# Layer-norm scale spread by two DMA transfers from ScalarE's queue, in place of diagonal matmuls, in a fused three-layer convolution block

## The chip, the cores and the metric

The kernel runs on one core of one Trainium2 chip. The time is the device time of one execution in microseconds (us); the kernel before takes 2544.49 us, the median of three runs (2544.07 to 2546.32).

## What is computed

The input is `x`, 16 images of 768 channels and 32 x 32 points, float32. Layer 0 and layer 1 are, cut to what matters:

```python
def _layernorm(x, gamma, beta):                       # over the 768 channels of a point
    mu = jnp.mean(x, axis=-1, keepdims=True)
    var = jnp.mean(jnp.square(x - mu), axis=-1, keepdims=True)
    return (x - mu) * jax.lax.rsqrt(var + EPS) * gamma + beta
...
h = jnp.einsum('bhwc,oc->bhwo', _gn(x), W1) + b1      # _gn: group norm, 32 groups
h = gelu(_layernorm(h, g1, beta1))
h = jnp.einsum('bhwc,oc->bhwo', h, W2) + b2
h = gelu(_layernorm(h, g2, beta2))
x = x + jnp.einsum('bhwc,oc->bhwo', h, W3) + b3
...
x_se = _gn(x).mean(axis=(2, 3)) @ W.T + b             # layer 1: one gate per image and channel
x = x + _gn(x) * hardsigmoid(x_se)
```

## The kernel before

Channels lie on the 128 partitions in six planes (`T = 6`), a tile is 512 points of an image (`TOK`), and an image has two tiles. For each image the program runs six phases `k = 0..5`: the three products, each on two tiles. A phase on TensorE (`phase`, L402) has 36 steps, each one 128 x 128 block of the weights against 512 columns. Each step is three float32r matmuls (L413 to L415), since operands are split in a high and a low part (`a_hi`, `a_lo`, `w_hi`, `w_lo`). So a phase has 108 large matmuls. Outputs 0 to 2 are finished at steps 16 to 18, outputs 3 to 5 at steps 34 to 36.

The order on every engine is written out by hand, and semaphores tie the engines. In phases 1 to 4 the layer norm of the product of the phase before (`q = k - 1`) runs beside the matmuls:

- ScalarE reads each finished output from PSUM (`take`: L471 into `t_ring`, L484 its square), GpSimd adds up the squares in `sqsum` (L544). Weights and biases are centred at the start, so the mean is zero.
- At step 13 TensorE sums `sqsum` over the partitions with four matmuls of one column (`ln_sum`, L361; each runs as two passes in the trace), into four columns of `small`.
- VectorE makes the variance (`ln_var`, L678), GpSimd raises it to -0.5 (`ln_rstd`, L548), 128 partitions x 4 numbers, one number for each of 512 points.
- Each partition needs all 512 numbers. VectorE splits them in two parts and multiplies an identity with them (`ln_diag`, L683, L685, L689 twice); after steps 21 and 23 TensorE multiplies the diagonals with a matrix of ones (`ln_broadcast`, L371), into a PSUM bank `bc`.
- VectorE multiplies the planes by `bc` in two halves (`normalise`, L700), ScalarE applies GELU (`gelu`, L490), and VectorE makes the two parts of the next phase's operand (`split`, L712 and L714). Half 0 of the operand for phase k+1 can be written from step 27 on, half 1 only when phase k is over. TensorE waits for half 0 before a phase, and for half 1 at its tenth step.

SyncE's queue issues all transfers: the next image's statistics input `xs` (L224) and operand (L232), the layer-1 weights `lw` (L244), the stores of the image before (L256), and, in phase 3, the two loads of the image itself into `x_sb` (L237), once those stores have landed. Once per image `spread_means` (L247) stores 128 x 6 numbers to memory and reads them back into all partitions.

Of the kernel before, what the change touches and what calls it, by code (L numbers as in the profile page):

```python
# [48 lines left out]

AT_LN_SUM, AT_LN_BC = 13, (21, 23)  # L50
AT_YG1, AT_YG2 = 20, 26
# [36 lines left out]
def program(nc, x, W1, b1, g1, beta1, W2, b2, g2, beta2, W3, b3, LW, Lb, out):  # L88
    x_v = x.rearrange("b (p t) h w -> b p t (h w)", p=P)
    out_v = out.rearrange("b (p t) h w -> b p t (h w)", p=P)  # L90
    m_dram = nc.dram_tensor("m_dram", (C,), F32, kind="Internal").ap()

    ctx = ExitStack()
    with ctx:
# [10 lines left out]
        small = psum("small", [P, 512])  # L105
        bc = psum("bc", [P, TOK])

# [10 lines left out]
        sq = sb("sq", [P, 2, TOK])  # L118
        diag = sb("diag", [P, 2, BLK, P], F32R)
        ident = sb("ident", [P, P])  # L120
# [16 lines left out]
        se = scal[:, 40:64].rearrange("p (w t) -> p w t", w=4)  # L137
        lnr_hi = sb("lnr_hi", [P, BLK], F32R)
        lnr_lo = sb("lnr_lo", [P, BLK], F32R)

# [30 lines left out]
        rstd_ready = sem("rstd_ready")  # L171
        rhi_ready = sem("rhi_ready")
        rlo_ready = sem("rlo_ready")
        diag_ready = sem("diag_ready")
        bc_ready = sem("bc_ready")
        t_ready = sem("t_ready")
# [14 lines left out]
        def at(im, per_image, k):  # L191
            return im.i * per_image + k
# [133 lines left out]
        def _(pe):  # L326
# [30 lines left out]
            def ln_sum(im, q):  # L357
                use_small(small_no(im, f"ln{q}"))
                pe.wait_ge(sq_used, at(im, (T - 1) * NLN, (T - 1) * (q + 1)))
                for b in range(BLK):  # L360
                    mm = nc.tensor.matmul(small[:, b:b + 1], sqsum[:, b * P:(b + 1) * P], ones[:, 0:1],  # L361
                                          start=True, stop=True)
                mm.then_inc(small_ready, 1)

            def ln_broadcast(im, q, part):
                if part == 0:
                    n = at(im, 2 * NLN, 2 * q)
                    if not (isinstance(n, int) and n == 0):
                        pe.wait_ge(t_ready, n)
                pe.wait_ge(diag_ready, at(im, 2 * NLN, 2 * q + part + 1))  # L370
                mm = nc.tensor.matmul(bc[:], ones_r[:], diag[:, part, :, :].rearrange("p a b -> p (a b)"),  # L371
                                      start=(part == 0), stop=(part == 1))
                if part == 1:
                    mm.then_inc(bc_ready, 1)

            def extras(im, k, s):
                if 1 <= k <= NLN:
                    if s == AT_LN_SUM:
                        ln_sum(im, k - 1)
                    if s in AT_LN_BC:  # L380
                        ln_broadcast(im, k - 1, AT_LN_BC.index(s))
                if im.kind != "first" and k == 0:
# [50 lines left out]
        def _(act):  # L433
# [52 lines left out]
            def gelu(im, q, o):  # L486
# [4 lines left out]
                    .then_inc(act_ready, 1)  # L491

            def phase(im, k):
                if 1 <= k <= NLN:
                    for o in range(HALF, T):
                        take(im, k - 1, o)
                if k == 0:
                    for half in range(2):
                        prep(im, 1, half)
# [19 lines left out]
        def _(pool):  # L519
# [26 lines left out]
            def ln_rstd(im, q):  # L546
                pool.wait_ge(small_used, small_no(im, f"ln{q}") + 1)
                nc.gpsimd.tensor_tensor(lnr, lnv, mhalf, ALU.pow).then_inc(rstd_ready, 1)  # L548

# [19 lines left out]
        def _(dve):  # L569
# [110 lines left out]

            def ln_diag(im, q):
                dve.wait_ge(rstd_ready, at(im, NLN, q + 1))
                nc.vector.tensor_copy(lnr_hi[:], lnr).then_inc(rhi_ready, 1)  # L683
                dve.wait_ge(rhi_ready, at(im, NLN, q + 1))
                nc.vector.tensor_tensor(lnr_lo[:], lnr, lnr_hi[:].bitcast(F32), ALU.subtract).then_inc(rlo_ready, 1)  # L685
                for part, r in enumerate((lnr_hi, lnr_lo)):
                    if part == 1:
                        dve.wait_ge(rlo_ready, at(im, NLN, q + 1))
                    nc.vector.tensor_tensor(diag[:, part, :, :], ident[:].unsqueeze(1).to_broadcast([P, BLK, P]),  # L689
                                            r[:].bitcast(F32).unsqueeze(2).to_broadcast([P, BLK, P]), ALU.mult) \  # L690
                        .then_inc(diag_ready, 1)

            def normalise(im, q, half):
                k = q + TILES
                if half == 0:
                    dve.wait_ge(bc_ready, at(im, NLN, q + 1))
                dve.wait_ge(ev_ready, at(im, T * NLN, T * q + HALF * (half + 1)))
                th = third(k, half)
                planes = t_ring[:, HALF * th:HALF * (th + 1), :]
                nc.vector.tensor_tensor(planes, planes, bc[:].unsqueeze(1).to_broadcast([P, HALF, TOK]), ALU.mult) \  # L700
                    .then_inc(t_ready, 1)
# [34 lines left out]
            def phase(im, k):  # L736
# [26 lines left out]
                if 1 <= k <= NLN:  # L763
                    q = k - 1
                    ln_var(im, q)
                    ln_diag(im, q)
                    normalise(im, q, 0)
# [73 lines left out]
```

## Time and profile before

| | us |
|---|---|
| median of 3 runs | 2544.49 |
| the profiled execution, its time | 2545.14 |
| the profiled execution, its span | 2543.4 |
| TensorE matmul busy (share) | 2485.3 (98%) |
| VectorE busy | 1610.8 (63%) |
| ScalarE busy | 870.6 (34%) |
| GpSimd busy | 628.6 (25%) |
| mean granted TensorE clock | 0.986 of full speed |

Busy matmul time counts from the start of one matmul to its modelled end, and neighbours overlap, so it says that TensorE nearly always has work, not how fast that goes. How long a matmul holds TensorE is read from the distance between two starts.

### The profile page before, as it was taken

The numbers are of one execution on the slowest core, as the hardware profiler recorded it, in microseconds if no ns is written. First come the engines' busy times: TensorE is split into PE (matmuls) and PEld (weight loads), VectorE is DVE, ScalarE is ACT, GpSimd is POOL, SyncE is SP. The second block draws the span as 40 slices with busy tenths as digits, with TensorE's granted clock in tenths as the row PEclk, the third lists the DMA queues.
The fourth block names the chain that finished last, engine by engine and source line by source line (L and its number), as shares of the span: only waits on it lengthen the run. The fifth ranks groups of instructions, "written<-read, shape, count | busy, mean of one in ns | idle before, by whom it ended". The sixth has DMA issues, their size and how long they took to land.

```text
span 2543.4 us, 28008 instructions
## 1 busy us (share of the span) xinstructions
PE 2485.3 (98%) x11248; PEld 2065.5 (81%) x11248; DVE 1610.8 (63%) x2116; ACT 870.6 (34%) x1260; POOL 628.6 (25%) x428
## 2 busy tenths in 40 slices
PE   5999999999999999999999999999999999999995
PEld 4888888888888888888888888888888888888884
DVE  5465756666575666766757575666766757576655
ACT  4332424333232342424324243332423324243330
POOL 0322313223031331313213031231313213032230
PEclk6999999999999999999999999999999999999998
DMA  7112422424133232422414123241422324123122
GB/s 263 51 34 77 141 67 76 138 74 144 60 111 107 74 134 83 142 72 69 145 65 153 55 93 120 77 141 61 135 101 69 133 77 141 67 89 125 44 100 93
DMA packets 109665, 254.33 MB, mean 100 GB/s; under 512 B 9440, under 2 KB 9440, under 8 KB 109024
## 3 DMA queue, kind: packets, MB, share of 16 engines
q1 hardware_dynamic: 109536, 252.54, 29.6%
q8 instruction: 89, 1.46, 0.2%
q14 instruction: 40, 0.33, 0.0%
HBM read 202.14 MB, written 50.38 MB: 99 GB/s over the span
## 4 chain that ended last, share of the span: by engine, by line
PE 95%; issue 2%; DVE 1%; DMA 1%; ACT 1%; POOL 0%; DVEq 0%; POOLq 0%; ACTq 0%
PE products L413 31%; PE products L415 30%; PE products L414 30%; PE small L361 2%; PE bc L371 1%; DVE w_lo L585 0%; ACT w_hi L450 0%; DMA x_sb<-in_L_conv_W 0%; PE small L334 0%; DMA xs<-in_x 0%; DVE t_ring L652 0%; PE products L345 0%; DMA m_all<-m_dram 0%; DVE x_sb L673 0%; DVE xstat L601 0%
## 5 line engine op out<-in xcount | busy, mean ns | idle before, releaser
L413 PE MATMUL products<-a_hi,w_hi 128*128 128x512 f32 x3456 | 1358.4, 393 | 5.5 <-DVE a_lo L714 5.5
L414 PE MATMUL products<-a_hi,w_lo 128*128 128x512 f32 x3456 | 1346.1, 389 | 0.0
L415 PE MATMUL products<-a_lo,w_hi 128*128 128x512 f32 x3456 | 1346.0, 389 | 0.0
L544 POOL TENSOR_TENSOR sqsum<-sqsum,sq 128x512 f32<-128x512 f32 x320 | 543.2, 1697 | 1211.8 <-ACT sq L484 1184.2
L413 PEld LDWEIGHTS products<-a_hi,w_hi 128*128 128x128 f32 x3456 | 649.5, 188 | 137.0 <-issue 5.8
L415 PEld LDWEIGHTS products<-a_lo,w_hi 128*128 128x128 f32 x3456 | 649.1, 188 | 137.4
L414 PEld LDWEIGHTS products<-a_hi,w_lo 128*128 128x128 f32 x3456 | 649.8, 188 | 131.3
L471 ACT ACTIVATE t_ring<-products,vec 128x512 f32<-128x512 f32 x384 | 267.1, 696 | 776.1 <-PE products L415 776.1
L490 ACT ACTIVATE t_ring<-t_ring,vec 128x512 f32<-128x512 f32 x384 | 278.4, 804 | 428.9 <-DVE t_ring L700 428.9
L712 DVE CAST a_hi<-t_ring 128x1536 fp32r<-128x1536 f32 x192 | 234.2, 1220 | 299.9 <-PE products L415 263.7
L714 DVE TENSOR_TENSOR a_lo<-t_ring,a_hi 128x1536 fp32r<-128x1536 f32 x192 | 395.0, 2057 | 20.7 <-DVE a_hi L712 0.9
L700 DVE TENSOR_TENSOR t_ring<-t_ring,bc 128x1536 f32<-128x1536 f32 x128 | 218.8, 1750 | 269.6 <-PE bc L371 269.6
L442 ACT ACTIVATE t_ring<-t_ring,scal 128x1536 f32<-128x1536 f32 x64 | 104.3, 1667 | 374.9 <-DMA t_ring<-in_x 241.3
L484 ACT ACTIVATE sq<-products,vec 128x512 f32<-128x512 f32 x320 | 224.4, 701 | 10.1 <-POOL sqsum L544 10.1
L722 DVE SCALAR_TENSOR_TENSOR x_sb<-products,vec,x_sb 128x512 f32<-128x512 f32 x192 | 136.8, 740 | 10.8 <-PE products L415 10.8
L548 POOL TENSOR_TENSOR scal<-scal 128x4 f32<-128x4 f32 x64 | 65.4, 1022 | 257.9 <-DVE scal L678 257.9
L727 DVE BATCH_NORM_STATS2 ystat<-x_sb 128x6 f32<-128x512 f32 x192 | 125.5, 681 | 0.5
L601 DVE BATCH_NORM_STATS2 xstat<-xs 128x6 f32<-128x512 f32 x192 | 120.1, 675 | 4.7 <-DMA xs<-in_x 4.1
L537 POOL TENSOR_TENSOR scal<-scal 128x1 f32<-128x1 f32 x32 | 17.7, 553 | 421.3 <-DVE scal L628 421.3
L652 DVE SCALAR_TENSOR_TENSOR lw<-lw,m_all 128x768 f32<-128x768 f32 x90 | 115.0, 1313 | 0.0
L673 DVE TENSOR_SCALAR x_sb<-x_sb,scal 128x1024 f32<-128x1024 f32 x96 | 101.1, 1108 | 0.0
L361 PEld LDWEIGHTS small<-ones,sqsum 128*128 128x128 f32 x512 | 66.9, 191 | 5.0
(59 smaller groups left out, 533.4 us busy)
## 6 DMA issues: line engine op xcount, KB each, us to landing
xs<-in_x SPq DMA_DIRECT2D x96, 512.0 KB, 5.5
t_ring<-in_x SPq DMA_DIRECT2D x64, 768.0 KB, 4.6
x_sb<-in_x SPq DMA_DIRECT2D x32, 1536.0 KB, 9.5
out<-x_sb SPq DMA_DIRECT2D x60, 768.0 KB, 5.1
lw<-in_L_conv_W SPq DMA_DIRECT2D x90, 384.0 KB, 3.7
m_all<-m_dram SPq DMA_DIRECT2D x16, 384.0 KB, 3.9
x_sb<-in_L_conv_W SPq DMA_DIRECT2D x2, 2304.0 KB, 8.7
t_ring<-in_L_conv_W SPq DMA_DIRECT2D x2, 2304.0 KB, 9.3
```

The costliest lines, as they stand in the source:

```text
L413: nc.tensor.matmul(acc, w_hi[:, layer, c, o, :], a_hi[:, c, :], start=(c == 0), stop=False)
L414: nc.tensor.matmul(acc, w_lo[:, layer, c, o, :], a_hi[:, c, :], start=False, stop=False)
L415: mm = nc.tensor.matmul(acc, w_hi[:, layer, c, o, :], a_lo[:, c, :], start=False, stop=(c == T - 1))
L471: nc.scalar.activation(t_ring[:, slot(k, o), :], products[:, o, :], ACT.Identity, bias=b, scale=1.0) \
L484: nc.scalar.activation(place, products[:, o, :], ACT.Square, bias=b, scale=1.0).then_inc(sq_ready, 1)
L490: nc.scalar.activation(t, t, ACT.Gelu, bias=bet[layer][:, o:o + 1], scale=gam[layer][:, o:o + 1]) \
L544: nc.gpsimd.tensor_tensor(sqsum[:], sqsum[:], sq[:, n % 2, :], ALU.add).then_inc(sq_used, 1)
L700: nc.vector.tensor_tensor(planes, planes, bc[:].unsqueeze(1).to_broadcast([P, HALF, TOK]), ALU.mult) \
L712: nc.vector.tensor_copy(hi, src).then_inc(hi_ready, HALF)
L714: nc.vector.tensor_tensor(lo, src, hi.bitcast(F32), ALU.subtract).then_inc(split_ready, HALF)
L722: nc.vector.scalar_tensor_tensor(out=xs_, in0=products[:, o, :], scalar=bias[2][:, o:o + 1], in1=xs_, op0=ALU.add, op1=ALU.add).then_inc(x ...
L727: nc.vector.bn_stats(ystat[:, o, tile, :], x_sb[:, tile, o, :]).then_inc(ystat_ready, 1)
```

## The change

The two diagonal matmuls, the four VectorE operations ahead of them and the PSUM bank go. In their place ScalarE's queue stores the 512 numbers (128 partitions x 4) to a buffer in memory, waits for that, and issues a load that puts all 512 numbers into every partition of `bc`, now in SBUF. These two issues stand in ScalarE's program behind the last three `take` of the product before and ahead of the first three of the next product. So that partition `p` holds the numbers of points 4p to 4p+3, `ln_sum` loads every fourth column of `sqsum` as weights. GpSimd waits, before it overwrites the four numbers, for the store of those before.

```diff
-AT_LN_SUM, AT_LN_BC = 13, (21, 23)
+AT_LN_SUM = 13
...
+    r_dram = nc.dram_tensor("r_dram", (TOK,), F32, kind="Internal").ap()
...
-        bc = psum("bc", [P, TOK])
...
-        diag = sb("diag", [P, 2, BLK, P], F32R)
+        bc = sb("bc", [P, TOK])
...
                 for b in range(BLK):
-                    mm = nc.tensor.matmul(small[:, b:b + 1], sqsum[:, b * P:(b + 1) * P], ones[:, 0:1],
+                    mm = nc.tensor.matmul(small[:, b:b + 1], sqsum[:, b:TOK:BLK], ones[:, 0:1],
                                           start=True, stop=True)
                 mm.then_inc(small_ready, 1)
-
-            def ln_broadcast(im, q, part):
-                if part == 0:
-                    n = at(im, 2 * NLN, 2 * q)
-                    if not (isinstance(n, int) and n == 0):
-                        pe.wait_ge(t_ready, n)
-                pe.wait_ge(diag_ready, at(im, 2 * NLN, 2 * q + part + 1))
-                mm = nc.tensor.matmul(bc[:], ones_r[:], diag[:, part, :, :].rearrange("p a b -> p (a b)"),
-                                      start=(part == 0), stop=(part == 1))
-                if part == 1:
-                    mm.then_inc(bc_ready, 1)
...
+            def spread_rstd(im, q):
+
+                act.wait_ge(rstd_ready, at(im, NLN, q + 1))
+                act.dma_start(r_dram.rearrange("(p b) -> p b", p=P), lnr).then_inc(r_stored, 16)
+                act.wait_ge(r_stored, 16 * at(im, NLN, q + 1))
+                n = at(im, 2 * NLN, 2 * q)
+                if n > 0:
+                    act.wait_ge(t_ready, n)
+                act.dma_start(bc[:], r_dram.partition_broadcast(P)).then_inc(bc_loaded, 16)
+
             def phase(im, k):
                 if 1 <= k <= NLN:
                     for o in range(HALF, T):
                         take(im, k - 1, o)
+                    spread_rstd(im, k - 1)
...
             def ln_rstd(im, q):
                 pool.wait_ge(small_used, small_no(im, f"ln{q}") + 1)
+                n = at(im, NLN, q)
+                if n > 0:
+                    pool.wait_ge(r_stored, 16 * n)
                 nc.gpsimd.tensor_tensor(lnr, lnv, mhalf, ALU.pow).then_inc(rstd_ready, 1)
...
-            def ln_diag(im, q):
-                dve.wait_ge(rstd_ready, at(im, NLN, q + 1))
-                nc.vector.tensor_copy(lnr_hi[:], lnr).then_inc(rhi_ready, 1)
-                dve.wait_ge(rhi_ready, at(im, NLN, q + 1))
-                nc.vector.tensor_tensor(lnr_lo[:], lnr, lnr_hi[:].bitcast(F32), ALU.subtract).then_inc(rlo_ready, 1)
-                for part, r in enumerate((lnr_hi, lnr_lo)):
-                    if part == 1:
-                        dve.wait_ge(rlo_ready, at(im, NLN, q + 1))
-                    nc.vector.tensor_tensor(diag[:, part, :, :], ident[:].unsqueeze(1).to_broadcast([P, BLK, P]),
-                                            r[:].bitcast(F32).unsqueeze(2).to_broadcast([P, BLK, P]), ALU.mult) \
-                        .then_inc(diag_ready, 1)
-
             def normalise(im, q, half):
                 k = q + TILES
                 if half == 0:
-                    dve.wait_ge(bc_ready, at(im, NLN, q + 1))
+                    dve.wait_ge(bc_loaded, 16 * at(im, NLN, q + 1))
```

ScalarE's program around the change, in phase 2 of the first image, before. Here L471 and L484 are `take`, and L490 is `gelu`.

```order
L471 ACTIVATE t_ring<-products,vec 128x512 [waits h_ready]
L484 ACTIVATE sq<-products,vec 128x512 [waits sq_used]
L471 ACTIVATE t_ring<-products,vec 128x512 [waits split_ready,h_ready]
L484 ACTIVATE sqsum<-products,vec 128x512 [waits small_ready]
L471 ACTIVATE t_ring<-products,vec 128x512 [waits h_ready]
```

The same place after, where L454 and L467 are `take`, and L479 and L484 are the two issues of `spread_rstd`:

```order
L454 ACTIVATE t_ring<-products,vec 128x512 [waits h_ready]
L467 ACTIVATE sq<-products,vec 128x512 [waits sq_used]
L479 DMA r_dram<-scal 128x4 [waits rstd_ready]
L484 DMA bc<-r_dram 128x512 [waits t_ready,r_stored]
L454 ACTIVATE t_ring<-products,vec 128x512 [waits split_ready,h_ready]
L467 ACTIVATE sqsum<-products,vec 128x512 [waits small_ready]
L454 ACTIVATE t_ring<-products,vec 128x512 [waits h_ready]
```

Two issues with their waits now stand between the `take` of output 5 of one product and that of output 0 of the next.

VectorE's program from the variance to the first split in the same phase, before:

```order
L678 TENSOR_SCALAR scal<-small 128x4 [waits small_ready]
L683 CAST lnr_hi<-scal 128x4 [waits rstd_ready]
L685 TENSOR_TENSOR lnr_lo<-scal,lnr_hi 128x4 [waits rhi_ready]
L689 TENSOR_TENSOR diag<-ident,lnr_hi 128x512
L689 TENSOR_TENSOR diag<-ident,lnr_lo 128x512 [waits rlo_ready]
L700 TENSOR_TENSOR t_ring<-t_ring,bc 128x1536 [waits ev_ready,bc_ready]
L700 TENSOR_TENSOR t_ring<-t_ring,bc 128x1536 [waits ev_ready]
L712 CAST a_hi<-t_ring 128x1536 [waits set_used,act_ready]
```

And after, where L675 is `ln_var`, L685 `normalise` and L697 the cast of `split`:

```order
L675 TENSOR_SCALAR scal<-small 128x4 [waits small_ready]
L685 TENSOR_TENSOR t_ring<-t_ring,bc 128x1536 [waits ev_ready,bc_loaded]
L685 TENSOR_TENSOR t_ring<-t_ring,bc 128x1536 [waits ev_ready]
L697 CAST a_hi<-t_ring 128x1536 [waits set_used,act_ready]
```

Four operations are gone, and the wait of the first multiplication is now one for a transfer.

## Rows read from the trace of the kernel before

**Rows 1.** The page: busy time of TensorE, and the chain that ended last.

```profile
PE 2485.3 (98%) x11248; PEld 2065.5 (81%) x11248; DVE 1610.8 (63%) x2116; ACT 870.6 (34%) x1260; POOL 628.6 (25%) x428
...
PE 95%; issue 2%; DVE 1%; DMA 1%; ACT 1%; POOL 0%; DVEq 0%; POOLq 0%; ACTq 0%
```

**Rows 2.** A group by line and shape (busy, mean ns), then a wait (us, times, longest).

```profile
L371 PE MATMUL bc<-diag,ones 128*128 128x512 f32 x128 | 49.8, 389 | 0.0
...
PE products L413 <- DVE a_lo L714: 5.5, 1, 5.5
```

**Rows 3.** Timeline of TensorE (start, duration), phases 3 and 4 of image 7.

```profile
1209.87 0.39 PE L413 MATMUL products<-a_hi,w_hi 128*128 128x512 f32 x1
...
1225.10 0.39 PE L371 MATMUL bc<-diag,ones 128*128 128x512 f32 x1
...
1226.69 0.39 PE L371 MATMUL bc<-diag,ones 128*128 128x512 f32 x1
...
1235.75 0.39 PE L413 MATMUL products<-a_hi,w_hi 128*128 128x512 f32 x1
```

**Rows 4.** Timelines of GpSimd, ScalarE and VectorE in the same two phases.

```profile
1220.60 1.02 POOL L548 TENSOR_TENSOR scal<-scal 128x4 f32<-128x4 f32 x1 [3.80 <-DVE scal L678]
...
1245.82 1.02 POOL L548 TENSOR_TENSOR scal<-scal 128x4 f32<-128x4 f32 x1 [3.85 <-DVE scal L678]
...
1221.90 0.69 ACT L471 ACTIVATE t_ring<-products,vec 128x512 f32<-128x512 f32 x1 [8.82 <-PE products L415]
...
1228.90 4.35 ACT L490 ACTIVATE t_ring<-t_ring,vec 128x512 f32<-128x512 f32 x6 [3.42 <-DVE t_ring L700]
...
1227.11 3.42 DVE L700 TENSOR_TENSOR t_ring<-t_ring,bc 128x1536 f32<-128x1536 f32 x2 [3.89 <-PE bc L371]
...
1232.29 1.76 DVE L714 TENSOR_TENSOR a_lo<-t_ring,a_hi 128x1536 fp32r<-128x1536 f32 x1
```

**Rows 5.** SyncE's issues in `spread_means`, then the landing times of L249 and L251.

```profile
1306.00 0.33 SPq L249 DMA_DIRECT2D m_dram<-scal  x1
1307.42 0.33 SPq L251 DMA_DIRECT2D m_all<-m_dram  x1
...
DMA to landing us min/median/max: 1.4/1.4/2.7
...
DMA to landing us min/median/max: 3.2/3.9/4.1
```

**Rows 6.** Windows in phases 2, 3 (two) and 4: last columns PEclk, DMA share, GB/s.

```profile
1348.50:1352.90 4.40, 4.40 (x21) 3.63 (x20) 1.54 (x4) 3.40 (x6) 1.47 (x2) 1.00 0.86 294
...
1218.60:1225.20 6.60, 6.60 (x35) 5.57 (x34) 3.46 (x9) 3.30 (x6) 1.82 (x2) 1.00 0.94 315
1225.20:1235.00 9.80, 9.80 (x45) 8.13 (x44) 6.14 (x4) 5.04 (x8) 1.78 (x2) 1.00 0.91 307
1245.00:1256.00 11.00, 11.00 (x52) 9.15 (x53) 4.70 (x7) 1.21 (x2) 1.02 (x1) 1.00 0.01 1
```

**Rows 7.** SyncE's issue of the two image loads in phase 3 of image 7.

```profile
1224.51 1.24 SPq L237 DMA_DIRECT2D x_sb<-in_x  x2
```

**Rows 8.** Weight loads of transposes (every sixth column) and `ln_sum`: timeline, then ns min/median/max.

```profile
9.67 3.66 PEld L345 LDWEIGHTS products<-ident,x_sb 128*128 128x128 f32 x18 [9.67 <-issue]
14.41 0.88 PEld L345 LDWEIGHTS products<-ident,x_sb 128*128 128x128 f32 x6 [1.07 <-DVE w_lo L585]
...
1218.48 1.08 PEld L361 LDWEIGHTS small<-ones,sqsum 128*128 128x128 f32 x8
...
L345 PEld LDWEIGHTS products<-ident,x_sb x72: 209/227/373, 9.7 to 51.4; 128*128 128x128 f32 x72
L361 PEld LDWEIGHTS small<-ones,sqsum x512: 187/192/192, 92.3 to 2473.2; 128*128 128x128 f32 x171
```

**Rows 9.** Timeline, start of phase 4 of image 7: GpSimd's adds and VectorE's split.

```profile
1235.94 6.03 POOL L544 TENSOR_TENSOR sqsum<-sqsum,sq 128x512 f32<-128x512 f32 x3 [8.81 <-ACT sq L484]
...
1238.15 2.66 DVE L714 TENSOR_TENSOR a_lo<-t_ring,a_hi 128x1536 fp32r<-128x1536 f32 x1
```

More of the change, by code:

```diff
@@ L137, in program @@
         se = scal[:, 40:64].rearrange("p (w t) -> p w t", w=4)
-        lnr_hi = sb("lnr_hi", [P, BLK], F32R)
-        lnr_lo = sb("lnr_lo", [P, BLK], F32R)
         x_flat = x_sb[:].rearrange("p a t n -> p (a t n)")[:, 0:T * C].rearrange("p (t c) -> p t c", t=T)
@@ L171, in program @@
         rstd_ready = sem("rstd_ready")
[L172 to L175, printed above, removed]
+        r_stored = sem("r_stored")
+        bc_loaded = sem("bc_loaded")
         t_ready = sem("t_ready")
@@ L379, in extras @@
                         ln_sum(im, k - 1)
-                    if s in AT_LN_BC:
-                        ln_broadcast(im, k - 1, AT_LN_BC.index(s))
                 if im.kind != "first" and k == 0:
@@ L765, in phase @@
                     ln_var(im, q)
-                    ln_diag(im, q)
                     normalise(im, q, 0)
```

## The prediction

> **What bounds the kernel now.** I read the page first: matmul busy time and the chain that ended last [rows 1]. TensorE is busy 98% of the span and holds 95% of the chain, so the kernel is as long as TensorE's own list of work plus the little that it waits. The waits show how little: in the steady part it waits for no operand, and the single wait of a product matmul for `a_lo` is 5.5 us, at the start [rows 2]. So anything taken out of TensorE's program should shorten the time by what it holds there, and anything that makes the next phase's operand late lengthens it.
>
> Next the timeline of TensorE in one phase [rows 3]. Phase 3 of image 7 starts at 1209.87 and phase 4 at 1235.75, so the phase lasts 25.88 us. The duration of 0.39 us in each row is not its price, because neighbours overlap. From one diagonal matmul at 1225.10 to the other at 1226.69 there are seven starts (two steps of three lie between them), 1.59 / 7 = 0.227 us each. That is what one 512-column matmul costs TensorE here.
>
> Then the timelines of the three other engines, for the spare time [rows 4]. The power on GpSimd ends at 1221.62, 11.75 us into the phase; in phase 4 it ends at 1246.84, 11.09 us in. The first multiplication by `bc` starts at 1227.11 (17.24 us in), and the last piece of half 0 is done at 1232.29 + 1.76 = 1234.05. This chain (multiply, three GELUs, cast, subtract) takes 6.94 us from the multiplication's start, and phase 4 starts 1.70 us after it. That is the spare time of the path that the change touches.
>
> **Removed.** The change takes 2 x 64 = 128 diagonal matmuls away (64 layer norms: four phases of 16 images) [rows 2]. At 0.227 us that is 29.0 us of TensorE. VectorE loses four operations per layer norm. I count this at nothing: VectorE stood idle 3.89 us ahead of the multiplication, waiting for the matmul [rows 4]. The shorter path from the power to `bc` matters only through the new date below.
>
> **Added: two transfers.** They are now the path from the power to the multiplication. A phase becomes 25.88 - 0.45 = 25.43 us long, so the multiplication must start by 25.43 - 6.94 = 18.49 us into the phase, or TensorE waits. No ScalarE transfer exists before. The nearest rows are the same pair of transfers, for other numbers, on SyncE's queue [rows 5]. From the issue of the 3 KB store to that of the load behind it 1.42 us pass, and the store's landing takes 1.4 us at the median and 2.7 at most. The load into all partitions, 384 KB where ours is 256 KB, lands in 3.2 to 4.1 us. In phase 4 the DMA engines are idle (share 0.01) [rows 6]. There: 11.09 + 0.1 to notice + 1.4 + 3.2 to 4.1 = 15.8 to 16.7 us, at least 1.8 us early. No cost.
>
> In phases 1 to 3 other transfers are in flight. Phase 3 is the worst, with a DMA share of 0.94 while our store is in flight and the image loads (issued at 1224.51, 14.64 us in) right behind [rows 6, 7]. Bound from below: 11.75 + 0.1 + 1.4 + 3.2 = 16.45 us, nothing lost. From above by the largest of the rows: 11.75 + 0.1 + 2.7 + 4.1 = 18.65 us, 0.16 us late. To that may come a slower multiplication. ScalarE is held by the wait for the store, so its next `take` starts at some 13.3 to 14.6 us instead of 12.03, and GpSimd's two additions move onto the multiplication, which now has both operands in SBUF. A VectorE operation of this size beside GpSimd's additions took 2.66 us where it takes 1.76 alone, so 0.9 us more [rows 4, 9]. Upper bound in a loaded phase: 1.06 us. I take 0.2 us in each phase 3 and nothing in phases 1 and 2, where the queue runs empty sooner (in phase 2 the share is 0.86 only until 1352.9, 15.4 us in [rows 6]): 15 x 0.2 = 3 us, between 0 and 3 x 15 x 1.06 = 48 us.
>
> What stands behind ScalarE's new wait: three `take`, six activations of 0.69 us, so 4.1 us at most. If the store lands by 14.6 us, they are over by 18.7 us, before the first GELU, which needs the multiplication's first half (before: 19.03 us in). The PSUM banks that they free are wanted only by the next phase. SyncE's queue and the order in it do not change, and 64 x 256 KB more is 6% of the bytes. Half 1 has its own date: its split starts when TensorE leaves the phase, and its GELUs end at 23.4 us before, so it has 2 us in hand.
>
> **Added: strided weights in `ln_sum`.** Every fourth column of `sqsum` puts 16 bytes between elements. The nearest rows are the transposes at the start, with 24 bytes between elements, against the unstrided loads of `ln_sum` at the same granted clock [rows 8]. With one load's own duration (its least of 0.21 and 0.19 us) taken off, the strided six come every (0.88 - 0.21) / 5 = 0.134 us, though each has 128 columns to multiply behind it, and the unstrided eight every (1.08 - 0.19) / 7 = 0.127 us. Eight passes at 0.007 us and 64 layer norms make 3.6 us. The first eighteen strided ones came every 0.21 us, which I can't explain by the stride, as the six behind them have the same; that would be 0.08 us x 512 = 42 us. I take 3 us, between 0 and 42.
>
> The Trainium skill (SBUF — State Buffer, under Door 1: The DMA port swizzle) speaks against this edit: SBUF has lines of 16 bytes, and an access that goes to a new line each time pays, so that float32 may be strided only within a line. The six strided loads above, each element on a line of its own, agree with it by at most 5%. By the rule at full weight the second rival below would be the forecast.
>
> **Sum.** -29.0 + 3 + 3 = -23.0 us. The profiled execution took 2545.14 us (span 2543.4 and 1.7 around it) and would take 2522.1; the median shown is 0.65 us lower, so 2521.5, said as 2521 us.
>
> **Rivals.**
>
> 1. *ScalarE's transfers wait behind SyncE's (slower).* Place: phase 3 of images 1 to 15. If the store is served only after what is in flight, and the load after the image loads, `bc` lands when those are done. The DMA engines are at 0.91 until 1235.0 [rows 6], so about 1235.5, 25.6 us in. With 6.94 us behind it the phase ends at 32.5, 7.1 us late, x 15 = 107 us: 2544.5 - 29 + 3 + 107 = 2625 us. It decides the sign from a landing about 1.7 us after 18.49, so 20.2 us into phase 3 (26 us / 15). For it: no row shows two queues of the core's own transfers at once. Against it: our load is issued, at some 14 us, ahead of the image loads' issue at 14.64. The Trainium skill (DMA: Bandwidth & Descriptors, Queues, rings and completion order) has each DMA engine take turns between queues, packet by packet; nothing here shows it for ScalarE's queue.
>
> 2. *The strided loads pay (slower).* At 0.08 us per pass, 42 us: 2544.5 - 29 + 42 + 3 = 2560 us. For it: the eighteen loads at 0.21 us. Against it: the six at 0.134.
>
> 3. *Every loaded phase is late a little.* Between 0.2 and 1.06 us in phases 1 to 3 of 15 images: 9 to 48 us, so 2528 to 2566 us, middle 2545. For it: the DMA share in all three, and landing times of 3.2 to 4.1 us that come from a quiet stretch. Against it: in phase 1 and 2 the engines fall idle before or soon after our load is issued.
>
> That the change does nothing can't be: the matmuls are gone from a program that TensorE bounds; only a stall of the same size could hide it.
>
> **How the numbers follow.** Forecast, 2514 to 2530 us: 0.64. Rival 1: 0.11. Rival 2: 0.10. Rival 3: 0.15. A measurement of this kernel tells 0.2% (5.1 us) from no change. Faster by more than that holds the forecast and a third of rival 3, and a weak form of rival 2: 0.70. Within: 0.07. Slower: 0.23. The range goes from 2514 (nothing added, and 1.5 us for the measurement) to 2562, which takes in rival 2 and most of rival 3 and leaves out rival 1 and the end of rival 3, some 0.14.
>
> **What would show it.** L371's rows gone and the phase 25.4 us long; phases 1, 2 and 4 without a TensorE wait; `ln_sum`'s eight loads within 1.2 us; the load of `bc` landing 16 to 17 us into phase 4 and 17 to 18.6 into phase 3; the waits of L413's successor for `a_lo` some 3 us in total. It is wrong if that wait is tens of us (rivals 1 and 3, told apart by whether phase 3 alone has it), or if `ln_sum` takes 1.6 us and more (rival 2).

## The result

The changed kernel takes 2769.65 us (median of four runs; 2765.69 to 2773.64) against 2544.72 us (median of four, with the profiled one): ratio 1.0883, 95% interval 1.0863 to 1.0903, so 225 us slower. The forecast was 2521 us, with a range of 2514 to 2562.

The page of the changed kernel: busy time, the DMA queues (packets, MB, share; q1 is SyncE's, q10 ScalarE's), then the chain that ended last.

```profile
PE 2574.4 (93%) x11120; PEld 2128.2 (77%) x11120; DVE 1540.7 (56%) x1860; ACT 875.0 (32%) x1260; POOL 671.4 (24%) x428
...
q1 hardware_dynamic: 109536, 252.54, 27.1%
q10 hardware_dynamic: 18432, 16.92, 2.8%
...
PE 58%; DVE 18%; DMA 16%; ACT 4%; issue 3%; POOL 2%; DVEq 0%; POOLq 0%; ACTq 0%
PE products L396 19%; PE products L397 18%; PE products L398 18%; DMA bc<-r_dram 8%; DMA r_dram<-scal 7%; DVE a_lo L699 4%; DVE t_ring L685 4%; ACT t_ring L473 3%; DVE a_hi L697 3%; PE small L357 3%; DVE lw L649 2%; POOL scal L545 2%; DVE x_sb L670 2%; DVE xstat L598 1%; DVE w_lo L582 0%
```

TensorE's share of the chain fell from 95% [rows 1] to 58%. The two new transfers hold 15% of it and bring VectorE, ScalarE and GpSimd into it with them. The 128 matmuls are gone (x11120 for x11248).

Groups of the changed kernel by line (busy, mean ns, idle before and its releaser), then a row of the waits (us, times, longest). L396 is L413 of before, L357 is L361, L685 is L700.

```profile
L685 DVE TENSOR_TENSOR t_ring<-t_ring,bc 128x1536 f32<-128x1536 f32 x128 | 281.0, 2235 | 603.7 <-DMA bc<-r_dram 603.7
L357 PEld LDWEIGHTS small<-ones,sqsum 128*128 128x128 f32 x512 | 124.3, 324 | 2.5
...
PE products L396 <- DVE a_lo L699: 144.2, 43, 7.5
```

Three things are new. TensorE waits for its operand 144.2 us in all, where it was 5.5 [rows 2]. The weight loads of `ln_sum` take 324 ns each at the mean, where the unstrided ones had a median of 192 [rows 8]. VectorE waits 603.7 us for `bc` to land; before, it waited 269.6 us for the `bc` of TensorE.

Landing times of the store (L479) and of the load of `bc` (L484), least, median and most:

```profile
DMA to landing us min/median/max: 1.4/3.9/6.2
...
DMA to landing us min/median/max: 3.0/3.4/9.6
```

The quiet pair on SyncE's queue had 1.4/1.4/2.7 and 3.2/3.9/4.1 [rows 5].

The worst phase, phase 3 of image 8: timelines of GpSimd, ScalarE's queue, SyncE's queue and VectorE. The phase starts at 1482.39.

```profile
1494.87 1.02 POOL L545 TENSOR_TENSOR scal<-scal 128x4 f32<-128x4 f32 x1 [3.89 <-DVE scal L675]
...
1495.92 0.33 ACTq L479 DMA_DIRECT2D r_dram<-scal  x1
1500.25 0.33 ACTq L484 DMA_DIRECT2D bc<-r_dram  x1
...
1498.75 1.24 SPq L233 DMA_DIRECT2D x_sb<-in_x  x2
...
1509.06 3.43 DVE L685 TENSOR_TENSOR t_ring<-t_ring,bc 128x1536 f32<-128x1536 f32 x2 [14.26 <-DMA bc<-r_dram]
```

The store is issued at 1495.92 and has landed 4.3 us later. By then SyncE has issued the image loads (1498.75), so the load of `bc` comes 1.5 us behind their issue: issued at 1500.25, used at 1509.06, 26.7 us into the phase where 18.5 was the latest date.

What the DMA engines did meanwhile: the queues in the windows 1495.9 to 1499.4, 1500.3 to 1504.4 and 1504.4 to 1509.1 (packets, MB, share).

```profile
q1 hardware_dynamic: 412, 1.06, 98.6%
q10 hardware_dynamic: 28, 0.00, 0.5%
...
q1 hardware_dynamic: 538, 1.10, 85.8%
q10 hardware_dynamic: 1, 0.00, 0.3%
...
q1 hardware_dynamic: 589, 1.17, 71.5%
q10 hardware_dynamic: 143, 0.26, 24.5%
```

Each of ScalarE's 128 transfers has 144 packets (18432 / 128). For 3.5 us after the issue of the store (128 runs of 16 bytes), SyncE's queue moved 1.06 MB and ScalarE's queue 28 packets. For the first 4 us after the issue of `bc`'s load, 1.10 MB of image data went and one packet of `bc`. Then the two moved together: the other 143 packets of `bc` beside 589 of SyncE's, and 0.85 MB of image data were still to come when `bc` had landed. So `bc` is held up by the image loads for 4 us and more, but it doesn't wait until they are done.

The date of the power moved as well. `ln_var` in phase 3 of image 8, first in the kernel before (that phase starts at 1363.36), then in the changed one (1482.39):

```profile
1373.88 0.14 DVE L678 TENSOR_SCALAR scal<-small 128x4 f32<-128x4 f32 x1
...
1494.63 0.16 DVE L675 TENSOR_SCALAR scal<-small 128x4 f32<-128x4 f32 x1
```

It starts 10.5 us into the phase before and 12.2 us after. VectorE has other work ahead of it (three operations on the image, the split of half 1, three more, four statistics), and began it 1.8 us before the phase while half 0 was finished early, but only 0.1 us before the phase when half 0 is late. So a late phase makes the next power late too: at the median of images 1 to 15 it ends 13.66 us into phase 3 and 14.25 into phase 4, where it was 11.75 and 11.09.

Then the clock. Timeline of TensorE at the starts of phases 3 and 4 of image 8, and a window (its third value from the end is the granted clock):

```profile
1482.39 0.79 PE L396 MATMUL products<-a_hi,w_hi 128*128 128x512 f32 x1 [2.86 <-DVE a_lo L699]
...
1516.04 0.79 PE L396 MATMUL products<-a_hi,w_hi 128*128 128x512 f32 x1 [5.65 <-DVE a_lo L699]
1516.63 0.63 PE L397 MATMUL products<-a_hi,w_lo 128*128 128x512 f32 x1
...
1519.61 0.40 PE L398 MATMUL products<-a_lo,w_hi 128*128 128x512 f32 x1
...
1516.00:1519.60 3.60, 3.56 (x8) 2.81 (x9) 3.50 (x4) 3.00 (x5) 2.18 (x1) 0.50 0.00 0
```

After the waits of 2.86 and 5.65 us the granted clock was at half (1.2 of 2.4 GHz). The first eight matmuls of phase 4 took 3.57 us instead of 8 x 0.227 = 1.82, 1.75 us more. Not every wait does that. Taking the first eight steps of a phase against their 5.44 us at full clock, in images 1 to 15: the 14 waits of up to 1.4 us were followed by 0.13 to 0.17 us more; of the 13 waits of 2.2 to 3.3 us four by 0.13 and nine by 1.5 to 2.8; the 16 longer ones by 1.5 to 2.9. In this execution the mean granted clock is 0.961 where it was 0.986.

The bill: -29 for the matmuls, +54 for the strided loads (64 x 0.84, measured below), +139 of waits for the operand (144.2 - 5.5). The rest of the 225 is about 61 us. The first eight steps after the waits take 53 us of it: 1.3 us at the mean in phase 3 and 2.2 in phase 4 of 15 images, most of it the low clock, and 2 us in phase 2. Another 5 us stand at the tenth step of phase 2, where the weights wait for half 1. The last 3 us stay open.

### The profile page after: what moved, and what is told of

It is laid out like the page before. It is cut to its first block, busy times and chain, and to the rows that moved or that the text cites. A ratio compares the mean times of both kernels' runs of the same rounds, so it can differ in the third digit from the quotient of the medians.

```text
span 2771.9 us, 27687 instructions
## 1 busy us (share of the span) xinstructions
PE 2574.4 (93%) x11120; PEld 2128.2 (77%) x11120; DVE 1540.7 (56%) x1860; ACT 875.0 (32%) x1260; POOL 671.4 (24%) x428
## 3 DMA queue, kind: packets, MB, share of 16 engines
q1 hardware_dynamic: 109536, 252.54, 27.1%
q10 hardware_dynamic: 18432, 16.92, 2.8%
## 4 chain that ended last, share of the span: by engine, by line
PE 58%; DVE 18%; DMA 16%; ACT 4%; issue 3%; POOL 2%; DVEq 0%; POOLq 0%; ACTq 0%
PE products L396 19%; PE products L397 18%; PE products L398 18%; DMA bc<-r_dram 8%; DMA r_dram<-scal 7%; DVE a_lo L699 4%; DVE t_ring L685 4%; ACT t_ring L473 3%; DVE a_hi L697 3%; PE small L357 3%; DVE lw L649 2%; POOL scal L545 2%; DVE x_sb L670 2%; DVE xstat L598 1%; DVE w_lo L582 0%
## 5 line engine op out<-in xcount | busy, mean ns | idle before, releaser
L396 PE MATMUL products<-a_hi,w_hi 128*128 128x512 f32 x3456 | 1385.9, 401 | 145.0 <-DVE a_lo L699 144.2
L397 PE MATMUL products<-a_hi,w_lo 128*128 128x512 f32 x3456 | 1364.8, 395 | 0.0
L398 PE MATMUL products<-a_lo,w_hi 128*128 128x512 f32 x3456 | 1363.9, 395 | 0.0
L538 POOL TENSOR_TENSOR sqsum<-sqsum,sq 128x512 f32<-128x512 f32 x320 | 586.2, 1832 | 1355.3 <-ACT sq L467 1327.2
L396 PEld LDWEIGHTS products<-a_hi,w_hi 128*128 128x128 f32 x3456 | 662.6, 192 | 303.4 <-DVE a_lo L699 164.0
L685 DVE TENSOR_TENSOR t_ring<-t_ring,bc 128x1536 f32<-128x1536 f32 x128 | 281.0, 2235 | 603.7 <-DMA bc<-r_dram 603.7
L454 ACT ACTIVATE t_ring<-products,vec 128x512 f32<-128x512 f32 x384 | 266.6, 694 | 964.8 <-DMA r_dram<-scal 634.7
L699 DVE TENSOR_TENSOR a_lo<-t_ring,a_hi 128x1536 fp32r<-128x1536 f32 x192 | 380.8, 1983 | 21.1 <-DVE a_hi L697 1.4
L697 DVE CAST a_hi<-t_ring 128x1536 fp32r<-128x1536 f32 x192 | 217.9, 1135 | 242.8 <-PE products L398 230.1
L467 ACT ACTIVATE sq<-products,vec 128x512 f32<-128x512 f32 x320 | 223.4, 698 | 29.3 <-POOL sqsum L538 29.3
L707 DVE SCALAR_TENSOR_TENSOR x_sb<-products,vec,x_sb 128x512 f32<-128x512 f32 x192 | 136.9, 740 | 11.1 <-PE products L398 11.1
L357 PEld LDWEIGHTS small<-ones,sqsum 128*128 128x128 f32 x512 | 124.3, 324 | 2.5
L357 PE MATMUL small<-ones,sqsum 128*128 128x1 f32 x512 | 115.1, 346 | 0.0
```

The lines of the kernel that those rows point to most:

```text
L357: mm = nc.tensor.matmul(small[:, b:b + 1], sqsum[:, b:TOK:BLK], ones[:, 0:1], start=True, stop=True)
L396: nc.tensor.matmul(acc, w_hi[:, layer, c, o, :], a_hi[:, c, :], start=(c == 0), stop=False)
L397: nc.tensor.matmul(acc, w_lo[:, layer, c, o, :], a_hi[:, c, :], start=False, stop=False)
L398: mm = nc.tensor.matmul(acc, w_hi[:, layer, c, o, :], a_lo[:, c, :], start=False, stop=(c == T - 1))
L454: nc.scalar.activation(t_ring[:, slot(k, o), :], products[:, o, :], ACT.Identity, bias=b, scale=1.0) \
L467: nc.scalar.activation(place, products[:, o, :], ACT.Square, bias=b, scale=1.0).then_inc(sq_ready, 1)
```

## The experiments

Median times stand against the kernel before on the same chip, 2545.3 to 2545.6 us.

**1. The strided loads alone, in the kernel before.**

```diff
-                    mm = nc.tensor.matmul(small[:, b:b + 1], sqsum[:, b * P:(b + 1) * P], ones[:, 0:1],
+                    mm = nc.tensor.matmul(small[:, b:b + 1], sqsum[:, b:TOK:BLK], ones[:, 0:1],
```

> The kernel before with one edit: ln_sum loads every fourth column of sqsum, as the changed kernel does (the scales then belong to other points). In the changed kernel the eight loads and their matmuls held TensorE 0.84 us longer in every phase, also in the first image, where it never waited. Theory A (the stride itself costs that): 64 x 0.84 = 54 us more, 2598 us, and the rows of the eight loads as in the changed kernel, some 0.32 us each. Theory B (the loads are slow only beside the changed kernel's transfers): no change, 2545 us.

2598.33 us, ratio 1.0208 (1.0193 to 1.0223): 52.8 us, theory A. The duration row of its weight loads (least, median, most in ns), where before had 187/192/192 [rows 8]:

```profile
L361 PEld LDWEIGHTS small<-ones,sqsum x512: 308/329/332, 93.4 to 2528.0; 128*128 128x128 f32 x171
```

**2, 3. How the cost grows with the step.** The same line, with `sqsum[:, b // 2 * 2 * P + b % 2:(b // 2 + 1) * 2 * P:2]` (8 bytes) and `sqsum[:, b:b + 3 * P - 2:3]` (12 bytes).

> The kernel before with ln_sum loading every second column (8 bytes from element to element; sums of other points, so the scales are wrong). Theory by lines of 16 bytes: two elements fall in each line, so the loads cost as contiguous ones, 0.19 us each, 2545 us. Theory by any step: they cost as at 16 bytes, 0.33 us, 2598 us.

> The same with every third column, 12 bytes. By lines of 16 bytes three of four elements open a line of their own, so nearly the full cost: 0.29 to 0.33 us per load, 2585 to 2598 us. By the step alone, above 8 bytes: 2598 us. If only a step of a whole line costs: 2545 us.

2546.56 us, ratio 1.0004 (0.9994 to 1.0013), and 2571.97 us, ratio 1.0104 (1.0087 to 1.0120). The same duration row of the two:

```profile
L361 PEld LDWEIGHTS small<-ones,sqsum x512: 193/196/197, 93.1 to 2475.0; 128*128 128x128 f32 x171
```

```profile
L361 PEld LDWEIGHTS small<-ones,sqsum x512: 252/261/264, 93.2 to 2499.7; 128*128 128x128 f32 x171
```

Contiguous 192, then 196, 261 and 329 ns for 8, 12 and 16 bytes. At 12 bytes half of the elements are alone in their 16 bytes, at 16 bytes all: 69 ns more is half of 137. The expectation for 12 bytes was too high. The Trainium skill (SBUF — State Buffer, under Door 1: The DMA port swizzle) gives SBUF lines of 16 bytes and wants at least two hits per line; the four durations agree with that. The same passage lets float32 stride by up to 4 elements for free. The measurements decide otherwise: 3 elements cost 69 ns and 4 cost 137.

**4. The changed kernel with contiguous loads, the order put right on VectorE.**

```diff
-                    mm = nc.tensor.matmul(small[:, b:b + 1], sqsum[:, b:TOK:BLK], ones[:, 0:1],
+                    mm = nc.tensor.matmul(small[:, b:b + 1], sqsum[:, b * P:(b + 1) * P], ones[:, 0:1],
...
-                nc.vector.tensor_tensor(planes, planes, bc[:].unsqueeze(1).to_broadcast([P, HALF, TOK]), ALU.mult) \
-                    .then_inc(t_ready, 1)
+                tokens = planes.rearrange("p h (b m) -> p h b m", b=BLK)
+                scale = bc[:].rearrange("p (m b) -> p b m", b=BLK).unsqueeze(1).to_broadcast([P, HALF, BLK, P])
+                nc.vector.tensor_tensor(tokens, tokens, scale, ALU.mult).then_inc(t_ready, 1)
```

> The changed kernel with contiguous weight loads in ln_sum; the order of the points is put right where VectorE reads bc (with a step of 16 bytes). Theory A: the 54 us come back, and since the power ends 0.84 us earlier in each phase, part of the waits too: 2769.7 - 54 - 15 x some 2.3 = 2680 us. Theory B: the stride costs nothing in TensorE, and the time stays above 2750 us. If VectorE is slower reading with a step, its rows of 1.75 to 2.2 us per half grow and eat some of it.

2862.21 us, ratio 1.1239 (1.1223 to 1.1256): 92.6 us slower than the changed kernel, not 90 faster. TensorE's loads came back, but VectorE's multiplication with a step of 16 bytes went to a median of 3.10 us per half, on the path:

```profile
L687 DVE TENSOR_TENSOR t_ring<-t_ring,bc x128: 2874/3104/4042, 100.9 to 2793.9; 128x1536 f32<-128x1536 f32 x128
...
PE products L396 <- DVE a_lo L700: 236.1, 49, 9.5
```

**5. The same, with the order put right on ScalarE.** Contiguous loads as in 4, `bc` read as it lies, and:

```diff
-                nc.scalar.activation(place, products[:, o, :], ACT.Square, bias=b, scale=1.0).then_inc(sq_ready, 1)
+                nc.scalar.activation(place.rearrange("p (b m) -> p m b", b=BLK), products[:, o, :], ACT.Square, bias=b, scale=1.0).then_inc(sq_ready, 1)
```

> The changed kernel with contiguous weight loads in ln_sum and bc read as it lies; instead ScalarE writes the squares so that points 4m+b stand at b*128+m. The loads of ln_sum come back to 0.19 us each, and nothing is strided on VectorE. Theory A: 54 us of TensorE back, and the power 0.84 us earlier in each phase, which takes as much off the three waits per image: 2769.7 - 54 - 15 x some 2.3 = 2680 us. If ScalarE's writes with a step cost as much as VectorE's reads did (half as much again), the square takes 1.0 us instead of 0.70, still in ScalarE's idle time. Rival: the wait of this kernel is set by SyncE's traffic alone, so that an earlier power buys nothing: 2716 us.

2759.54 us, ratio 1.0841 (1.0824 to 1.0858). Only 10 us less, though 54 us of TensorE's work are gone; both expectations missed. Squares take 1.21 us, in idle time, but the waits grew from 144.2 to 177.8 us:

```profile
PE products L396 <- DVE a_lo L699: 177.8, 44, 8.3
...
1427.47 1.51 SPq L220 DMA_DIRECT2D xs<-in_x  x2
...
1429.83 0.33 ACTq L479 DMA_DIRECT2D r_dram<-scal  x1
1433.70 0.33 ACTq L484 DMA_DIRECT2D bc<-r_dram  x1
```

And in the changed kernel, phase 1 of image 8 too:

```profile
1434.82 1.51 SPq L220 DMA_DIRECT2D xs<-in_x  x2
...
1437.67 0.33 ACTq L479 DMA_DIRECT2D r_dram<-scal  x1
1441.17 0.33 ACTq L484 DMA_DIRECT2D bc<-r_dram  x1
```

Here the store goes out 0.85 us after SyncE's last issue, there 1.34 us. The load of `bc` follows 4.72 and 4.84 us after SyncE's last issue. Over images 1 to 15 the store of phase 1 lands 15.5 us into the phase in both kernels, at the median, though here it is issued 0.4 us earlier. So the landing of the store hangs on what SyncE has queued, hardly on when ScalarE issues it, and work saved ahead of the store turns into waiting.

**6. Other traffic cut down, in the changed kernel; 7. the same in the kernel before.** For example, for the image:

```diff
-                sp.dma_start(x_sb[:, tile, :, :], x_v[im.i, :, :, tile * TOK:(tile + 1) * TOK]) \
+                w = TOK if im.i == 0 else 16
+                sp.dma_start(x_sb[:, tile, :, 0:w], x_v[im.i, :, :, tile * TOK:tile * TOK + w]) \
```

> The changed kernel with SyncE's other traffic cut down: from the second image on the loads of statistics input, of the image itself and of the gate weights, and all stores but the last image's, move 16 columns instead of all (statistics, gates and most of the output are left out). Operand loads stay. Theory C (the two new transfers are late because they share the DMA engines with that traffic): stores of r land in 1.4 us, loads of bc in 3.3 us in every phase, TensorE waits nowhere, 2544.5 - 29 + 54 = 2570 us. Theory D (the round trip and ScalarE's hold are too long by themselves): waits stay, above 2700 us.

> The kernel before with SyncE's traffic cut down as in the quiet run of the changed kernel (from the second image on 16 columns instead of all for statistics, image, gate weights and stores, which leaves out statistics, gates and most of the output). It is the control: if no transfer binds the kernel before, 2545 us; the image loads landing sooner can't help TensorE, which waits for none.

2579.41 us, ratio 1.0132 (1.0116 to 1.0149), and 2545.39 us (1.0000, 0.9989 to 1.0010). That is theory C, some 9 us above its figure: 190 of the 225 us are gone with the traffic, while the kernel before doesn't feel it. Landing times of the store and of `bc`'s load in run 6:

```profile
DMA to landing us min/median/max: 1.4/1.9/3.4
DMA to landing us min/median/max: 3.0/3.7/5.0
```

**8. Only the two image loads later.**

```diff
                     sp.wait_ge(stored, im.i * 4 * 16)
+                    sp.wait_ge(bc_loaded, 16 * at(im, NLN, 3))
```

> The changed kernel, but SyncE issues the two image loads of phase 3 only when bc of that phase has landed. Theory C, in its form of the first rival (the load of bc shares the engines with 3 MB of image loads issued before it): it lands in 3.5 to 4.5 us instead of 8.9, phase 3 is 4.5 us shorter, and TensorE's clock doesn't fall at the start of phase 4 (1.7 us): 15 x 6.2 = 93 us less, 2677 us. Theory D: what is late in phase 3 is the store, and the load only follows: less than 20 us less, about 2755 us.

2688.7 us, ratio 1.0557 (1.0541 to 1.0573), 81 us less. Landing times of its store and load:

```profile
DMA to landing us min/median/max: 1.4/3.4/6.3
...
DMA to landing us min/median/max: 3.0/3.3/4.0
```

The load's longest landing fell from 9.6 to 4.0 us, the store's stayed at 6.3. So issuing the image loads ahead of `bc` cost 81 of the 225 us. The stores, late behind SyncE's other transfers, are most of what is left beside the 54 us of the strided loads.

**9. All bytes moved, but SyncE held back until `bc` has landed.**

```diff
                     spread_means(im)
+                    sp.wait_ge(bc_loaded, 16 * at(im, NLN, 1))
                     for r in range(2, 4):
...
+                if prev:
+                    sp.wait_ge(bc_loaded, 16 * at(im, NLN, 2))
                 if nxt:
                     load_stats(after(im), 4)
...
                     store(before(im), range(0, HALF))
+                    sp.wait_ge(bc_loaded, 16 * at(im, NLN, 3))
                     store(before(im), range(HALF, T))
```

> The changed kernel with every transfer of its own in place, but SyncE holds back, in phases 1, 2 and 3, what it would issue there until bc of that phase has landed (one wait each: ahead of the gate weights in phase 1, of the fifth statistics load in phase 2, of the second pair of stores, with the image loads behind it, in phase 3). Theory C (ScalarE's transfers are served after what SyncE has issued before them): stores of r land in 1.4 to 2 us, loads of bc in 3.0 to 3.5, the four phases take 26.3 us as in the quiet run, 2544.5 - 29 + 54 = 2570 to 2580 us. Theory D (the round trip is too long by itself, or the engines are merely busy on average): above 2700 us, as the same bytes move in the same phases.

2578.66 us, ratio 1.0130 (1.0115 to 1.0145). The same bytes, issued later, cost nothing more than leaving them out (run 6), so the amount of traffic isn't the cause. (Not all of them move in the same phase as the expectation says: the image loads of image 8 are issued 25.4 us into phase 3 and move in phase 4.) Since nothing of SyncE's is in flight beside the two transfers in phases 1 to 3 here, the run can't tell "behind SyncE's" from "beside SyncE's"; for that the packets counted above speak. Landing times of the store and of `bc`'s load, then the wait for the operand:

```profile
DMA to landing us min/median/max: 1.4/1.4/3.3
DMA to landing us min/median/max: 3.1/4.2/5.1
...
PE products L400 <- DVE a_lo L703: 8.4, 8, 5.5
```

**10. Runs 5 and 9 together; 11. and the variance earlier; 12. its control.** Run 11 adds, and run 12 makes in the kernel before:

```diff
                     excite(EXCITE_EARLY.get(k, ()))
+                if 1 <= k <= NLN:
+                    ln_var(im, k - 1)
...
                     q = k - 1
-                    ln_var(im, q)
```

> The same with ln_sum's contiguous loads and ScalarE writing the squares in the order that they need. Both costs of the changed kernel are then gone and only the saving stands: TensorE without the 128 broadcast matmuls, 2544.5 - 29.0 = 2515.5 us, to 2522 if single phases still wait. If ScalarE's longer squares (1.2 us for 0.70) delay the GELUs behind them, each of three phases per image waits up to 1 us: 2560 us.

> The held-back, contiguous version with VectorE making the variance ahead of the statistics of the next image instead of behind them. If the waits left in phases 2 and 3 (1.2 and 1.7 us) come from the power ending at 12.8 and 13.4 us instead of 11.5, they go: power at 11.5 in phases 1 to 3, each phase 25.44 us, 2515.5 to 2520 us, faster than the kernel before by 1%. If the path of the two transfers is too long by itself beside ScalarE's longer squares, phases 2 and 3 stay over 26 us and the time over 2555 us.

> Control: the kernel before with the same move of the variance. Its broadcast matmuls wait for steps 21 and 23 in any case, and VectorE then stands idle for them, so nothing changes: 2545 us, within 0.2%.

Run 10: 2570.0 us, ratio 1.0096 (1.0081 to 1.0111); phase 1 took 25.44 us, phases 2 and 3 still 26.5 and 27.1 at the median, as the power there ends at 12.8 and 13.4 us. Run 11: 2525.03 us, ratio 0.9923 (0.9911 to 0.9936), 20 us faster than the kernel before. Run 12: 2545.39 us, 1.0001 (0.9992 to 1.0010). GpSimd, ScalarE's queue and TensorE in phase 1 of image 8 of run 11; the last two rows are the first matmuls of phases 1 and 2:

```profile
1314.25 1.02 POOL L549 TENSOR_TENSOR scal<-scal 128x4 f32<-128x4 f32 x1 [2.92 <-DVE scal L679]
...
1315.31 0.33 ACTq L483 DMA_DIRECT2D r_dram<-scal  x1
1316.72 0.33 ACTq L488 DMA_DIRECT2D bc<-r_dram  x1
...
1304.18 0.39 PE L400 MATMUL products<-a_hi,w_hi 128*128 128x512 f32 x1
...
1329.62 0.39 PE L400 MATMUL products<-a_hi,w_hi 128*128 128x512 f32 x1
```

The power ends 11.1 us in, the load goes out 1.41 us behind the store, and the phase lasts 25.44 us: the 25.43 of the forecast. So the first term was right. The 45 us between runs 10 and 11 are what the late variance cost, and the control shows that the move alone gains nothing where no phase is late. Of the 29 us some 9 are missing: about 4 in the first image, where SyncE isn't held back and phases 1 to 4 are late, and 4 in single phases 2 and 3 of the others.

**13, 14. The date itself, in the kernel before**, with `AT_LN_BC = (25, 27)` and `(29, 31)` for `(21, 23)`.

> The kernel before with its two broadcast matmuls after steps 25 and 27 instead of 21 and 23: the multiplication starts 2.72 us later, where the trace of before leaves 1.70 us. If that spare time was read rightly, each of 64 phases gets a wait of 1.02 us, 65 us: 2610 us, with the granted clock as before. If the spare time is larger than read, nothing: 2545 us.

> The same after steps 29 and 31: 5.44 us later, so a wait of 3.74 us in each of 64 phases, 239 us: 2784 us, if a wait costs only itself. In the changed kernel the granted clock fell to half after the wait of 5.65 us and the first matmuls after it took 0.43 us instead of 0.23, some 1.7 us more; if the waits here do that too, 64 x 1.7 = 109 us more, 2893 us.

2639.5 us, ratio 1.0369 (1.0353 to 1.0384), and 2904.08 us, ratio 1.1410 (1.1390 to 1.1429). Starts of phases after a wait, TensorE's timeline, first in run 13, then in run 14:

```profile
1384.73 0.50 PE L413 MATMUL products<-a_hi,w_hi 128*128 128x512 f32 x1 [0.90 <-DVE a_lo L714]
1385.07 0.39 PE L414 MATMUL products<-a_hi,w_lo 128*128 128x512 f32 x1
```

```profile
1584.37 0.80 PE L413 MATMUL products<-a_hi,w_hi 128*128 128x512 f32 x1 [3.62 <-DVE a_lo L714]
1584.96 0.63 PE L414 MATMUL products<-a_hi,w_lo 128*128 128x512 f32 x1
```

The wait is 0.90 us and phase 1 lengthens by 1.06, where 1.02 was expected, so the 1.70 us of spare time were read rightly. The cost in run 13 is 94 us, not 65. Only 48 phases have that wait, but phases 2, 3 and 4 lengthen by 1.55, 1.22 and 1.46 us at the median and phase 5 by 0.61, which with the 1.06 makes 5.9 us per image. In phase 2 some 0.33 us of it stand at the tenth step, where the weights wait for half 1, whose split comes behind other work on VectorE. At the start of phase 5 TensorE waits for VectorE to read out the product before (1.2 us).

In the rows shown the matmuls after a wait of 0.90 us stood at 0.39, after 3.62 us at 0.63, the duration of half clock, without any transfer in play. TensorE's waits for the operand in run 14:

```profile
PE products L413 <- DVE a_lo L714: 179.6, 49, 5.5
```

That 2904 us came so near the expected 2893 is partly luck. The expectation had 64 waits of 3.74 us (239 us) and 109 us of low clock. There are 48 of 3.62 us, 174 us without the one at the start, and TensorE waits 58 us more for VectorE in phases 4 and 5; the first eight steps after the 48 waits, at 2.0 us more each, add some 97 us. That leaves 30 us open.

## Why the prediction was wrong

- *What bounds the kernel; 29.0 us removed.* Right. Run 11's phase is 25.44 us, and run 13 confirmed the spare time of 1.70 us.
- *The two transfers, the step that failed.* "From above by the largest of the rows: 11.75 + 0.1 + 2.7 + 4.1 = 18.65 us" put a loaded phase's price at rows from a quiet stretch. The store took 3.9 us at the median and 6.2 at most, the load up to 9.6, and `bc` was used 26.7 us into phase 3. With waits and clock the term of 3 us (bound 48) was 200 us (225 + 29 - 54), and runs 6 and 9 brought it down to some 9. Phases 1 and 2, counted at nothing because "the queue runs empty sooner", had late stores too: SyncE issues there just ahead of the power.
- *The date of the power*, a part of the same sum, was taken over from before as 11.75 us. It was 13.5 us in the phase shown. The strided loads alone bring it to 11.95 us; in a phase that follows a late half 0, VectorE's other work puts `ln_var` at 12.2 us, and the power ends 1.3 us behind that. Runs 10 and 11 show what the second costs in the held-back version, 45 us.
- *Rival 1* (0.11) had the place and most of the mechanism: held up by SyncE's transfers. Its argument against, that our load is issued ahead of the image loads' 14.64 us, fell because it assumed the power and the store on time; the store was late itself and carried the load's issue past that of the image loads. Not as the rival has it, `bc` landed before the image loads were done. Its 107 us lacked the stores of phases 1 and 2 and the clock; the image loads alone were 81 us (run 8). Of the turns by packet, cited there from the Trainium skill (DMA: Bandwidth & Descriptors, Queues, rings and completion order), these rows show no even exchange: 28 packets of one queue beside 412 of the other, later 143 beside 589, as the profile counts packets. Whether ScalarE's packets wait in the DMA engines or ahead of them stays open.
- *Strided weights.* 3 us forecast, bound 42; measured 53. The six loads at 0.134 us misled; of the two disagreeing rows for the same instruction [rows 8], the eighteen at 0.21 us were near the truth (1.80 us for eight passes is 0.225). Why the six were quicker stays open. Rival 2, which I gave 0.10, was right, and its 42 us were too few.
- *Not in the sum: the clock.* No wait of TensorE in the steady part of the profile of before was there to show it. A late operand cost its wait and, after most waits of 2.2 us and more, 1.5 to 2.9 us on top.
- *The multiplication beside GpSimd's additions*: 2.24 us at the mean for 1.75, within the bound of 0.9 us more; single ones took up to 2.86, beyond it. *Half 1 has 2 us in hand*: too much in phase 2, where the tenth step waits in the changed kernel and in run 13.

## What to carry to other kernels

A transfer on a second queue isn't ahead of what the first queue has issued: price a short store or load on the critical path by the backlog at its date, and put the other queue's issues behind it if it must be prompt. Where a phase's operand has a date, read its spare time and count a miss as the wait, the matmuls at half clock behind a long one, and what the late phase delays in the next. Read float32 weights with two elements in each 16 bytes, avoid a step of 16 bytes in VectorE's operands, or pay for the reordering where an engine is idle.

## What the runs showed of the hardware

- A float32 weight load of 128 columns: 192 ns contiguous, 196, 261, 329 ns with steps of 8, 12, 16 bytes. VectorE's 128 x 1536 multiplication: least 1.75 us, with one operand at a step of 16 bytes 2.87 us. ScalarE's square of 128 x 512 writing with a step of 512 bytes: 1.21 for 0.70 us.
- With 1 MB and more issued on SyncE's queue ahead of it, a store of 2 KB on ScalarE's queue landed after up to 6.2 us; with SyncE held back (run 9) after 1.4 us at the median and 3.3 at most.
- After a wait of 0.90 us TensorE went on at full clock in all 48 cases of run 13; after waits of 3.62 us the next eight steps took 1.5 to 3.0 us more, 2.0 at the mean, with matmuls at half clock among them (run 14).
